# A graph-network stack on one core: one-hots of the attention layer made on ScalarE, and two node stages reordered

## The edit

Three stages are edited.

Attention stage. VectorE's `select` goes. ScalarE makes both one-hots in two operations each, |offset| and relu(1 - |offset|): `sel` from `iota` and `rel`, one `Abs` for each tile (`offset`) and one `Relu` for a group (`select`); the turned one-hot `sel_t` from a row of offsets (destination - base, one byte for each edge) which SyncE broadcasts to all partitions once an iteration (`rel_b`), with the partition's number subtracted (`offset_t`, `select_t`). TensorE's `transpose` and the PSUM tile `pst` go. `sel` is made a step later than before (for m, not c). The weights are written twice, to `wx` and to the PSUM tile `w_ps`, and `message` reads the latter. VectorE loads the 16 bases of an iteration at once. `spread(m)` at the end of a step becomes `spread(a)` behind `windows(a,0)`. GpSimd reads the indices straight from `src_sb`, its stream is unrolled (no hardware loop), and the copies `idx` go. The tiles `row` share memory with `sel`, so ScalarE clears `acc` only when VectorE's set-up is done.

Embedding stage. Offsets are computed (a subtraction of bases, a cast to bytes) and stored as `rel_row`; ScalarE does `relu(at 1)` ahead of `copy_out(at 2)`.

Node stage after the mean layer. Rewritten: PSUM has four buffers of two banks, steps run over four chunks (`new`, `mid`, `old`, `last`), TensorE turns `acc` back directly (no `stage`), ScalarE normalizes and, the product by column gone, four transposes (`flip`) of the scaled table give the columns, which ScalarE copies to `acc3` (`own_columns`); everything is unrolled.

```diff
@@ edges_gat, SyncE @@
+                    hold(sp, ph, sel_t_done, (c.n + 1) * NB)
+                    sp.dma_start(rel_b[c.p][:, :], dram["rel_row"][:, bass.ds(c.n * (NB * RUN), NB * RUN)].broadcast_to([P, NB * RUN])
+                                 ).then_inc(rel_in[c.p], 16)
                     hold(sp, ph, both_done, c.n + 1)
@@ GpSimd @@
+                for n in range(ITERS):
+                    r = n % RING
+                        pool.wait_ge(win_done, (n * NB + b + 1) * GT)
@@ ScalarE @@
+                act.wait_ge(setup, 4)
                 for k in range(PLANES):
...
+                def offset_t(c, b):
+                    if b == 0:
+                        act.wait_ge(rel_in[c.p], c.k * 16 + 16)
                     act.wait_ge(exp_in, g + 3 + NB)
+                    nc.scalar.activation(sel_t[b % 2][:, :], rel_b[c.p][:, b * RUN:(b + 1) * RUN], ACT.Abs,
+                                         bias=minus[:, 0:1]).then_inc(off_t_done, 1)
+                def select_t(c, b):
+                    act.wait_ge(off_t_done, c.n * NB + b + 1)
+                    nc.scalar.activation(sel_t[b % 2][:, :], sel_t[b % 2][:, :], ACT.Relu, scale=-1.0,
+                                         bias=1.0).then_inc(sel_t_done, 1)
+                def offset(c, b):
+                    act.wait_ge(win_done, (g + 1) * GT + (RING - 2) * NB * GT)
+                    for t in range(GT):
+                        last = nc.scalar.activation(sel[c.p][:, b * GT + t, :], sh["iota"][:, :], ACT.Abs, scale=-1.0,
+                                                    bias=sh["rel"][:, bass.ds(g * GT + t, 1)])
+                    last.then_inc(off_done, 1)
...
                     if m:
                         copy_src(m)
-                        copy_sel(m, 3)
                         copy_att(m)
-                    if c:
-                        copy_sel(c, 0)
-                        copy_sel(c, 1)
-                        copy_sel(c, 2)
+                    for b in range(NB):
+                        if c:
+                            offset_t(c, b)
+                        if m:
+                            offset(m, b)
+                        if c:
+                            select_t(c, b)
+                        if m:
+                            select(m, b)
                     if m:
                         weights(m)
                         shrink(m)
@@ VectorE @@
+                def bases_of(c):
+                    dve.load(regs, sh["dst_sb"][0:1, bass.ds(c.n * SEG, SEG)])
+                    return [dve.snap(r, min_val=0, max_val=PAD_DST) for r in regs]
...
                     if a:
                         message(a, 2)
-                        add(a, 0, True)
-                    if c:
-                        select(c, 0)
+                        bases = bases_of(a)
+                        add(a, 0, bases, True)
...
                     if m:
+                        dve.wait_ge(w_done, m.n + 1)
                         message(m, 0)
                         message(m, 1)
@@ TensorE, the order of a step @@
                         values(m)
                     if a:
                         windows(a, 0)
+                        spread(a)
+                    if c:
+                        expand(c, 0)
                     if m:
                         tile_ends(m)
-                        expand(m, 3)
                     if a:
                         windows(a, 1)
                     if c:
-                        transpose(c, 0)
+                        expand(c, 1)
                     if m:
                         carry_lanes(m)
                     if a:
                         windows(a, 2)
                     if c:
-                        expand(c, 0)
-                        transpose(c, 1)
+                        expand(c, 2)
                     if m:
                         edge_maxima(m)
                     if a:
                         windows(a, 3)
...
                     if m:
                         falls(m)
                     if c:
-                        expand(c, 2)
-                    if m:
-                        spread(m)
-                    if c:
-                        transpose(c, 3)
+                        expand(c, 3)
@@ nodes_mean, the orders of a step (new, mid, old, last = s, s-1, s-2, s-3) @@
+ TensorE:  turn(old)   back(new)      flip(last)        product(old)
+ ScalarE:  relu(old)   normalize(mid) own_columns(last) deviations(new)
+ VectorE:  shifts(mid) residual(new)  table(old)
```

More of the change, by code:

```diff
@@ L1061, in edges_gat @@
         is_last = ph.sb("is_last", [P, TILES])
-        row = {n: ph.sb(f"row_{n}", [HEADS, TILES], I32) for n in ("first", "last", "prev", "next")}
         pass_on, pass_back = ph.sb("pass_on", [HEADS, 2, TILES]), ph.sb("pass_back", [HEADS, TILES])
         rows = [ph.sb(f"rows{i}", [P, SEG, DW]) for i in range(RING)]
-        idx = [ph.sb(f"idx{i}", [P, SEG], I32) for i in range(RING)]
         sel = [ph.sb(f"sel{i}", [P, SEG, P]) for i in range(2)]
@@ L1113, in edges_gat @@
         added = S("added", GT)
-        one = sel[1][0:HEADS, :, :].rearrange("h t e -> h (t e)")[:, 0:TILES]
+        spare = [s[0:HEADS, :, :].rearrange("h t e -> h (t e)") for s in sel]
+        one = spare[1][:, 0:TILES]
+        row = {"first": ph.sb("row_first", [HEADS, TILES], I32), "last": spare[1][:, TILES:2 * TILES].bitcast(I32),
+               "prev": spare[0][:, 0:TILES].bitcast(I32), "next": spare[0][:, TILES:2 * TILES].bitcast(I32)}
         by_edge = lambda w: w[:, 0:SEG * WC].rearrange("p (t n) -> p t n", n=WC)
@@ L1381, in step @@
                     if a:
[L1382 to L1384 removed]
+                        add(a, 2, bases)
                     if m:
@@ L2048, in _ @@
                 act.preload_act_table_set(EXP_LN)
-                def step(at):
-                    if at(0):
-                        c = at(0)
-                        if not (isinstance(c.n, int) and c.n < 2):
-                            act.wait_ge(back_done, c.n - 1)
-                        for k in range(KH):
-                            last = nc.scalar.activation(stage[c.p][:, k, :], acc[:, k, bass.ds(c.n * CN, CN)], ACT.Copy)
-                        last.then_inc(staged, 1)
-                    if at(1):
-                        nm.relu(act, at(1), mm_done)
-                    if at(0):
-                        nm.deviations(act, at(0))
@@ new lines, in normalize, with deviations @@
+                def normalize(n):
+                    act.wait_ge(shift_done, n + 1)
+                    after(act, xT_done, n - 1)
+                    for t in range(CT):
+                        last = nc.scalar.activation(norm[n % 2][:, t, :], X[n % DEEP][:, t, :], ACT.Identity,
+                                                    bias=shift[n % 2][:, t:t + 1], scale=rstd[n % 2][:, t:t + 1])
+                    last.then_inc(norm_done, 1)
+                def deviations(n):
+                    act.wait_ge(mv_done, n + 1)
+                    nc.scalar.activation(std[n % 2][:, :], mv[n % 2][:, :, 1], ACT.Ln,
+                                         bias=sh["eps"][:, 0:1]).then_inc(log_done, 1)
+                    act.wait_ge(log_done, n + 1)
+                    after(act, shift_done, n - 1)
+                    after(act, norm_done, n - 1)
+                    nc.scalar.activation(rstd[n % 2][:, :], std[n % 2][:, :], ACT.Exp, scale=-0.5).then_inc(std_done, 1)
@@ L2066, in _, with step, shifts @@
+                def step(new, mid, old, last):
+                    if old is not None:
+                        relu(old)
+                    if mid is not None:
+                        normalize(mid)
+                    if last is not None:
+                        own_columns(last)
+                    if new is not None:
+                        deviations(new)
+                unrolled(step)
             @block.vector
             def _(dve):
-                def residual(c):
-                    dve.wait_ge(back_done, c.n + 1)
-                    dve.wait_ge(x_in[c.n % AHEAD], c.n // AHEAD * 16 + 16)
+                def shifts(n):
+                    dve.wait_ge(std_done, n + 1)
+                    after(dve, norm_done, n - 1)
+                    nc.vector.scalar_tensor_tensor(out=shift[n % 2][:, :], in0=mv[n % 2][:, :, 0], scalar=-1.0,
+                                                   in1=rstd[n % 2][:, :], op0=ALU.mult, op1=ALU.mult).then_inc(shift_done, 1)
@@ L2090, in step @@
-                def step(at):
-                    if at(2):
-                        scaled(at(2))
-                    if at(0):
-                        residual(at(0))
-                        nm.normalize(dve, at(0))
-                staggered(dve, step, 2)
+                    dve.wait_ge(x_done, n + 1)
+                    for t in range(CT):
+                        last = nc.vector.bn_stats(stats[n % 2][:, t, :], x[:, t, :])
+                    last.then_inc(stats_done, 1)
```

(27 more changed lines are left out.)

234 lines of the change are left out of this document (117 added, 117 removed).

## The program it belongs to

```
h = relu(layernorm(x)); x += schnet(h, edges, edge_weight, edge_attr)   # filters by edge, summed by destination
h = relu(layernorm(x)); x += elu(gat(h))                                # attention, 8 heads of 32
h = relu(layernorm(x)); x += segment_sum((h@W + b)[src], dst) / degree  # mean layer
h = relu(layernorm(x)); x += two GCN layers (256 -> 64 -> 2) with batch norms, @ Wd + bd

gat:  hw = h @ W.T;  a_s = sum(hw*att_src), a_d = sum(hw*att_dst)       # by head
      logits = leaky_relu(a_s[src] + a_d[dst]);  m = segment_max(logits, dst)
      e = exp(logits - m[dst]);  alpha = e / (segment_sum(e, dst) + 1e-16)
      out = segment_sum(alpha * hw[src], dst) + bias
```

## The kernel as it stood

| | |
|---|---|
| median of 3 runs | 5817.79 us (5814.14 to 5822.13) |
| the profiled execution | 5819.96 us, span 5818.2 us |
| TensorE busy | 4193.3 us (72% of the span) |
| VectorE busy | 3748.1 us (64%) |
| GpSimd busy | 3534.6 us (61%) |
| ScalarE busy | 1534.4 us (26%) |
| mean granted TensorE clock | 0.803 |

### One profiled run, no edit

One profiled execution on the slowest core, in us unless ns is written; L12 is line 12 of the kernel. 1 busy time (PEld: TensorE's weight loads), 2 busy tenths in 40 slices (PEclk: granted clock), 3 DMA queues, 4 the chain that ended last, 5 costly groups with the idle time before them and its releaser, 6 DMA issues. The chain is left out here.

```text
span 5818.2 us, 87770 instructions
## 1 busy us (share of the span) xinstructions
PE 4193.3 (72%) x24069; PEld 3457.8 (59%) x24069; DVE 3748.1 (64%) x8398; ACT 1534.4 (26%) x2511; POOL 3534.6 (61%) x3559
## 2 busy tenths in 40 slices
PE   4999999999869888888866555555563333333793
PEld 3888888888658888888855555555543333333231
DVE  4999999999548888888875444444453333333673
ACT  3766666676221111111123000000020000000570
POOL 1677777776037777777702777777627777777003
PEclk8999999999978888888887777777785555555796
DMA  5433333333334444444434333333331111111243
GB/s 164 128 102 104 103 105 103 104 103 96 95 102 110 107 107 104 106 103 102 103 106 123 105 105 105 105 105 105 108 102 32 27 27 27 27 27 27 72 113 104
DMA packets 417658, 538.48 MB, mean 93 GB/s; under 512 B 200349, under 2 KB 289577, under 8 KB 417353
## 3 DMA queue, kind: packets, MB, share of 16 engines
q0 software_dynamic: 154912, 381.74, 24.1%
q1 hardware_dynamic: 262442, 152.99, 9.8%
HBM read 482.43 MB, written 58.81 MB: 93 GB/s over the span
## 5 line engine op out<-in xcount | busy, mean ns | idle before, releaser
L1881 POOL DMA_INDIRECT l_rows<-tmp_tab,src_sb x1664 | 1576.8, 948 | 517.9 <-issue 496.3
L1994 PE MATMUL l_psa<-l_sel,l_rows 128*128 128x128 f32 (+1 forms) x4992 | 998.3, 376 | 1076.9 <-DVE l_sel L1893 819.7
L1994 PEld LDWEIGHTS l_psa<-l_sel,l_rows 128*128 128x128 f32 (+1 forms) x4992 | 878.5, 248 | 1197.5 <-DVE l_sel L1893 908.3
L1907 DVE TENSOR_TENSOR acc<-acc,l_psa 128x256 f32 (+1 forms) x1664 | 583.8, 351 | 1242.8 <-PE l_psa L1994 1076.1
L495 POOL DMA_INDIRECT l_rows<-tmp_tab,l_idx x832 | 883.7, 1062 | 373.4 <-issue 252.0
L1159 POOL DMA_INDIRECT l_rows<-tmp_tab,l_idx x832 | 891.8, 1072 | 297.3 <-issue 219.8
L793 PE MATMUL l_psw<-l_fw,l_ssp 128*128 128x256 f32 x3328 | 763.1, 382 | 0.0
L793 PEld LDWEIGHTS l_psw<-l_fw,l_ssp 128*128 128x128 f32 x3328 | 615.9, 190 | 153.7 <-issue 77.3
L1473 PE MATMUL l_psa<-l_sel,l_rows 128*128 128x128 f32 x3328 | 597.8, 308 | 33.7 <-DVE acc L1361 26.4
L1361 DVE TENSOR_TENSOR acc<-acc,l_psa 128x384 f32 x832 | 460.5, 554 | 169.2 <-issue 67.6
L1473 PEld LDWEIGHTS l_psa<-l_sel,l_rows 128*128 128x128 f32 x3328 | 501.8, 216 | 59.5 <-DVE acc L1361 36.2
(11 more groups left out here) (311 smaller groups left out, 5711.4 us busy)
## 6 DMA issues: line engine op xcount, KB each, us to landing
l_rows<-tmp_tab,l_idx POOLq DMA_INDIRECT x1664
l_edge<-in_edge_t SPq DMA_DIRECT2D x104, 256.0 KB
l_rows<-tmp_tab,src_sb POOLq DMA_INDIRECT x1664
tmp_x<-n_X SPq DMA_DIRECT2D x39, 512.0 KB
n_X<-in_x SPq DMA_DIRECT2D x26, 512.0 KB
tmp_tab<-n_O POOLq DMA_DIRECT2D x26, 512.0 KB
l_win<-tmp_att_tab SPq DMA_DIRECT2D x832, 8.0 KB
n_X<-tmp_x SPq DMA_DIRECT2D x26, 512.0 KB
```

What stands on the lines that cost most here:

```text
L1881: nc.gpsimd.indirect_dma_start(out=rows[g % ROWS][:, t, :], out_offset=None, in_=table[:, :], in_offset=bass.IndirectOffsetOnAxis(ap=sh["s ...
L1907: nc.vector.tensor_tensor(a, a, p, ALU.add).then_inc(added, 1)
L1994: last = nc.tensor.matmul(by_tile(g)[0:n, t, k * P:(k + 1) * P], rows[b][:, t, f:f + n], sel[b][:, t, :], start=True, stop=True)
```

## A guess before measuring

VectorE's written order was taken to bound the attention step. Attention -40, embedding -11 and node stage -45 make -96 us; from 5819.96, less 2.2 for the median, that gives 5722 us, with 5635 to 5780 for 8 in 10.

## Measured

Run time went down by 1.5%.

The changed kernel takes 5729.9 us (median of 4 runs, 5729.2 to 5731.5) against 5816.9 us (4 runs of the kernel before beside them): the ratio is 0.985, 95% interval 0.9833 to 0.9867. That is 87.0 us less; the forecast was 5722 us, 96 us less. The profiled execution has a span of 5729.4 us, 88.8 us under the 5818.2 of before.

What follows compares the result with a forecast made beforehand.

Steps and rivals of the forecast that it cites:

- VectorE's written order: Attention stage: VectorE's own operation order bounds the step and falls from 23.1 to 20.5 us.
- its term for the load: Attention stage, VectorE: one load of 16 registers behind message 2 adds 1.0 us a step; bounds free to 1.7 us.
- my fast rival: Attention stage: TensorE's clock stays up or drops only behind the rescale; step 20.5 us, total 5640 us; chance 0.18.
- ScalarE's selections: Attention stage: ScalarE's new one-hot work, 11.7 us a step added, 13 to 17 us in all, stays hidden under 20.5 us.
- Gathers: Attention stage, GpSimd: gathers take 0.95 us plus 0.30 us each, 20 us a step, just under the floor.
- removed loads: Attention stage, VectorE: three of four register loads go; two were uncovered, so 1.2 us a step less.
- the wait for `spread`: Attention stage: VectorE's rescale waits for TensorE's moved `spread`, 2.1 us at the low clock; 1.7 us a step taken, bounds 0 and 2.1.
- the rival "gains nothing": Attention stage: low clock lasts into the second window group, or ScalarE's refills come late; step 23.1 us, 5765 us; chance 0.22.
- the end of the unrolled loop: Attention stage: every sixth step is some 3.3 us longer; 0.55 us a step added in the sum.
- The start: Attention stage: ScalarE's clearing of the accumulator waits for set-up, first operand 11 us later; +3.5 us, bounds 0 and +11.
- my chain of VectorE and ScalarE: Node stage after the mean layer: residual, statistics, deviation and shift take 4.6 us a chunk; 5.3 us taken, about -45 us.
- The Trainium skill's inference: Attention stage: by it gathers stay as they are, 21.4 us a step, giving 5657 us; the forecast expected shorter gathers.

Runs made afterwards that it cites:

- reordered kernel: The changed kernel with one line moved: `spread(a)` ahead of `windows(a, 0)` instead of behind it; 5596.4 us, ratio to before 0.9624.
- experiment 1: The changed kernel with `spread(a)` moved ahead of `windows(a, 0)`; 5596.4 us, ratio to before 0.9624, a step of 20.70 us.
- experiment 7: The reordered kernel with the window bases loaded by four loads of four registers instead of one of sixteen; 5628.3 us, a step of 21.31 us.
- experiment 5: Three kernels, each the changed one with one part as before: attention edge function 5737.4 us, embedding's ScalarE order 5751.6 us, node stage after the mean layer 5786.6 us.
- experiment 6: Message weights read from SBUF instead of PSUM: 5724.6 us in the changed kernel, 5640.5 us in the reordered kernel.
- experiments 2 and 3: Nine unread products added in TensorE's stop ahead of `windows(a, 0)`: in the changed kernel 5629.0 us, in the reordered kernel 5610.1 us.

## Looking back

### Why the prediction was right, and where it was not

**Right.** VectorE's written order bounds the attention step once its waits are away. I summed it to 20.5 us; a normal step of the reordered kernel takes 20.4 to 20.7. That total holds although its term for the load was 0.4 us too high; which other term was too low was not traced. The step of experiment 1 is my fast rival's: I gave it 122 us less for the stage plus 56 for the nodes, 5640. Measured were 5596; of the 44 us between them 17 are the step (20.70 with the loop instead of 21.05), 17 the node stages and 7 the untouched stages. Only its condition, a clock that stays up, was wrong: the clock stays down and the order does it. ScalarE's selections were hidden as forecast, at 0.72, 1.26, 0.62 and 0.61 us a group (the four short ones together 1.26, where I took 1.12). Gathers came to 0.95 us. The 16-register load left 0.58 us where I took 1.0, and removed loads counted as I had it (experiment 7). The parts of the sum add up (experiment 5).

**The step that failed: the wait for `spread`.** The mechanism, its place and its clock were as forecast; its size was not. I took 1.7 us a step, from 2.1 us in 80% of them. TensorE's side was right: 6.2 us from the first tile to the end of `spread`; the trace has 2215.82 to 2222.01. VectorE's side was wrong: I let it need 4.1 us from the start of `windows(a,0)`, with all of message 1 (1.2) and a load of 0.9 in it. Message 1 had already run for a while when the tiles began, since both follow the end of message 0, and the trace has VectorE ready after 2.88 us (2215.82 to 2218.70). The wait is then 6.44 - 2.88 = 3.56 us; less the load, that would be left anyway, 3.0 in this step. Over all steps it is 23.30 - 20.70 = 2.60 us, not 1.7. Also, the upper bound of 2.1 was none: I had bounded the clock, and not the two start times.

Over the whole loop I had counted 22.2 + 0.55 = 22.75 us a step and got 23.30, 26 us over 48 steps. The wait alone is 0.9 us a step more than I took; the end of the unrolled loop, for which I had added 0.55 us a step, costs less, so that the step without the wait is 20.70 and not 21.05. The stage's end is 7.5 us longer, which I had not in the sum (its last two rescales wait 2.18 and 3.95 us more for `spread`). The start was 1.7 us instead of 3.5. So -40 + 26 + 7.5 - 1.8 = -8.3, and -8.4 was measured. By the range of attention, the rival "gains nothing" (a step of 23.1) was nearest, for the wrong reason: in the steps read the low clock did not last into the second window group (0.69 us from tile to tile there, from 2223.36 on), and no wait of TensorE for ScalarE's selections is among those of the stretch.

**Terms that were too small.** In the embedding stage I multiplied 9 to 10 chunks by 1.4 and charged 2 us for two operations and a store. The trace of the changed kernel has these products:

```profile
55.61 3.62 PE L325 MATMUL n_psO<-n_w,n_hT 128*128 128x256 f32 x16
...
59.94 3.62 PE L325 MATMUL n_psO<-n_w,n_hT 128*128 128x256 f32 x16
```

A chunk takes 4.33 us, 1.65 less and not 1.39: the products take 3.62 instead of 3.72 us, and each starts before the transposes ahead of it have ended. From the product at 46.97 us to the one nine chunks later it is 53.85 us before and 38.96 now, 14.9 us less, and the last product's wait of 2.26 us is gone too: some 17 of the 18.6 us measured. The added operations lay beside TensorE.

In the node stage I took 5.3 us a chunk for fear of the lower clock. VectorE in time, two of its residuals, two chunks apart:

```profile
4208.43 1.66 DVE L2123 SCALAR_TENSOR_TENSOR n_X<-n_psU,inv,n_X 128x256 f32<-128x256 f32 x4
...
4217.51 1.66 DVE L2123 SCALAR_TENSOR_TENSOR n_X<-n_psU,inv,n_X 128x256 f32<-128x256 f32 x4
```

That is 4.54 us a chunk, my chain of VectorE and ScalarE (4.6), and 12 x 0.76 = 9 us are the 54.7 against 45. In this steady part TensorE has no stop longer than 0.6 us and its back-transposes take 1.04 us for eight, as in the earlier trace rows, the higher level. These two errors, 17 us, and 7 us in the untouched stages made up for most of the 32 us by which the attention stage fell short: the good total was in part luck.

**The Trainium skill's inference** (SBUF — State Buffer, Who interferes with whom), by which a `tensor_tensor` with two SBUF inputs wouldn't delay a gather's descriptors, gave 5657 instead of 5640 us for the fast rival. The runs speak against it: in experiment 6 the place of one input alone differs, and the mean gather takes 1055 instead of 948 ns.

### What to carry to other kernels

When two steps of a pipeline are joined or reordered, list each small product whose result another engine's next long group waits for, and put it ahead of the bulk work, above all where the producing engine has just stood still and runs at its lower clock: here one line was worth 133 us, more than the 87 us that the whole change brought. To bound such a wait, take both start times from the trace, not only the durations. And judge an edit again when the bound moves: the weights in PSUM were worth 0 and then 44 us.

### What the runs showed of the hardware

- A stop of 1.9 to 2.9 us of TensorE is followed, at once or a tile later, by tiles of 1.28 us, at 1.2 GHz; with 2.2 us of products that nobody reads in it they take 0.67 us, at 2.4 GHz. The mean granted clock of the stage rose from 0.85 to 0.95 (experiments 2 and 3), and the kernel with `spread` first did not get faster. The same products behind a stop of 3.96 us run at the lower clock themselves, 4.21 us instead of 2.27.
- A gather's time on GpSimd depends on where an operand of VectorE's multiplication lies: 948 ns on the mean with one operand in PSUM, 1055 with both in SBUF, and single ones of 0.94 and 1.30 us stand side by side.
- ScalarE's `Abs` of 512 columns from bytes takes 0.72 us, its `Relu` of as many in f32 0.62 us (188 of the first, 376 of the second in the changed kernel's stretch).
- A register load of 16 values behind a 1.2 us operation leaves 0.58 us of idle time on VectorE, one of 4 values 0.64 us in two of four places and nothing in the others.
